# Sixteen C rows of a selective scan: stored in DRAM and loaded to 128 partitions, in place of matmul spreads

### Which function is being tuned?

```python
x_dbl = jnp.einsum('bkdl,kcd->bkcl', xs, x_proj_weight)
dts, Bs, Cs = jnp.split(x_dbl, [R_RANK, R_RANK + N_STATE], axis=2)
...
def step(h_prev, t):
    x_t, dt_t, B_t, C_t = t
    dA = jnp.exp(dt_t[..., None] * A)
    dBx = (dt_t * x_t)[..., None] * B_t[:, :, None, :]
    h = dA * h_prev + dBx
    y = jnp.einsum('bkdn,bkn->bkd', h, C_t)
    return (h, y)
```

### Which lines change?

`rest` holds the fp32 rows of B and C, 16 and 16 for each of four directions. The C rows are stored from there to DRAM, four stores of 64 KB for an image, and each state's row is loaded from DRAM to the 32 partitions of each direction (512 KB for a state), all on SyncE's queue. States 0 and 1 of image 0 stay with TensorE and ScalarE. `rows` and the regrouping loads hold B alone. The copies that overwrite `rest` wait for the stores, and the loads of image 1 wait until the old row has been used for the last time.

```diff
+            for o in range(DIRS):
+                sp.dma_start(d["rows"][m, o], rest[32 * o + NS:32 * o + 2 * NS, :]).then_inc(rest_stored, 16)
+            sp.wait_ge(rest_stored, 16 * DIRS * (m + 1))
+        def load_c(m, n):
+            sp.dma_start(c_rep[:, n, :], d["rows"][m, :, n].unsqueeze(1).broadcast_to([DIRS, 32, L])).then_inc(c_loaded[n], 16)
...
-            for g in (0, 2, 1, 3):
+            for g in range(NS // GROUP):
                 sp.dma_start(rows[:, m, g, :], d["parts"][m]...[g]).then_inc(rows_loaded[m][g], 16)
+        store_rows(0)
+        for n in range(C_DIRECT, DIRECT):
+            load_c(0, n)
         regroup(0)
+        for n in range(DIRECT, NS):
+            load_c(0, n)
         win.load_constants(sp, d)
+        store_rows(1)
         regroup(1)
+        for n in range(NS):
+            sp.wait_ge(weighted, PER_IMAGE - NS + n + 1)
+            load_c(1, n)
...
-    for m in range(B):
-        for n in range(NS):
-            for h in range(2):
-                put(n - AHEAD if m == 0 else (m - 1) * PER_IMAGE + C_AT + n, "C", m, n, h)
+    for n in range(C_DIRECT):
+        for h in range(2):
+            put(n - AHEAD, "C", 0, n, h)
...
             elif kind == "split":
+                act.wait_ge(rest_stored, 16 * DIRS * m)
...
-            if u % DB == 0:
-                pool.wait_ge(evacuated, use_number("C", u // DB, n, 1) + 1)
+            if t < C_DIRECT:
+                pool.wait_ge(evacuated, use_number("C", 0, n, 1) + 1)
+            elif u % DB == 0:
+                pool.wait_ge(c_loaded[n], 16 if n < C_DIRECT else 16 * (u // DB + 1))
```

More of the change, by code:

```diff
@@ L817, in _ @@
                     sp.dma_start(dst[:, :], d[name]).then_inc(sc.loaded, 16)
-                sp.dma_start(sc.pick[:, 0:2 * DIRECT, :], d["pick"]).then_inc(sc.loaded, 16)
+                sp.dma_start(sc.pick[:, 0:DIRECT + C_DIRECT, :], d["pick"]).then_inc(sc.loaded, 16)
                 sp.dma_start(sc.sel_f32, d["sel"].rearrange("p n m -> p (n m)")).then_inc(sc.loaded, 16)
@@ L1010 @@
 DIRECT = 6
+C_DIRECT = 2
 SPLIT_AT = (0, 1)
 RAW_AT, XS_AT = 6, (8, 9)
-C_AT = 36
 MERGE_AT, TOKENS_AT = (10, 14), (4, 5)
@@ L1117, in scan_tiles @@
     t.rest, t.left, t.part = sb("rest", [P, L]), sb("left", [P, L]), sb("part", [P, 3, L], BF16)
-    t.rows = sb("rows", [SROWS, B, 2 * NS // GROUP, L], BF16)
+    t.rows = sb("rows", [SROWS, B, NS // GROUP, L], BF16)
     t.c_rep = sb("c_rep", [P, NS, L])
@@ L1137, in selective_scan @@
              "mid_ready", "parts_ready", "exp_ready", "b_full", "multiplied", "scanned", "weighted", "last_weighted", "skip_ready", "summed",
-             "y_ready", "y_last_ready", "ds_ready", "parts_stored", "split_done", "raw_done", "xs_done", "rest_ready")
+             "y_ready", "y_last_ready", "ds_ready", "parts_stored", "rest_stored", "split_done", "raw_done", "xs_done", "rest_ready")
     (sel_ready, a_exp, a_ready, filled, full, evacuated, dt_ready, xs_ready, dx_ready, high_ready, left_ready,
      mid_ready, parts_ready, exp_ready, b_full, multiplied, scanned, weighted, last_weighted, skip_ready, summed,
-     y_ready, y_last_ready, ds_ready, parts_stored, split_done, raw_done, xs_done, rest_ready) = map(ph.sem, names)
-    rows_loaded = [[ph.sem(f"rows_loaded{m}{g}") for g in range(2 * NS // GROUP)] for m in range(B)]
+     y_ready, y_last_ready, ds_ready, parts_stored, rest_stored, split_done, raw_done, xs_done, rest_ready) = map(ph.sem, names)
+    rows_loaded = [[ph.sem(f"rows_loaded{m}{g}") for g in range(NS // GROUP)] for m in range(B)]
+    c_loaded = [ph.sem(f"c_loaded{n}") for n in range(NS)]
     quadrant = lambda o: slice(32 * o, 32 * o + 32)
@@ L1152, in _, with store_rows @@
     def _(sp):
+        def store_rows(m):
+            if m:
+                sp.wait_ge(evacuated, use_number("split", m, 0, 1) + 1)
+            else:
+                sp.wait_ge(rest_ready, 2)
+            for o in range(DIRS):
[3 more added lines that the diff above has]
+            sp.dma_start(c_rep[:, n, :], d["rows"][m, :, n].unsqueeze(1).broadcast_to([DIRS, 32, L])).then_inc(c_loaded[n], 16)
         def regroup(m):
@@ L1170, in use, with pick, spread @@
             return bounce[n % BOUNCES]
[L1172 to L1175, removed]
+        def pick(out, slot, h):
+            return nc.tensor.matmul(out, sc.pick[:, slot, :], rest[:, half(h)], start=True, stop=True)
+        def spread(out, m, n, h):
+            g = n // GROUP
             if h == 0:
@@ L1226, in fill @@
             for h in range(2):
-                last = spread(inputs[t % 2][:, half(h)], u // DB, n, 0, h, t < DIRECT)
+                out = inputs[t % 2][:, half(h)]
+                last = pick(out, n, h) if t < DIRECT else spread(out, u // DB, n, h)
             last.then_inc(b_full, 1)
@@ L1235, in turn @@
             elif kind == "C":
-                spread(out[:, :], m, n, 1, h, m == 0 and n < DIRECT).then_inc(full, 1)
+                pick(out[:, :], DIRECT + n, h).then_inc(full, 1)
             elif kind == "split":
@@ L1314, in turn @@
             if kind == "C":
-                if m:
-                    act.wait_ge(weighted, m * PER_IMAGE - NS + n + 1)
                 out(src[:, :], c_rep[:, n, half(h)], ACT.Copy).then_inc(evacuated, 1)
             elif kind == "split":
+                act.wait_ge(rest_stored, 16 * DIRS * m)
                 out(src[:, :], rest[:, half(h)], ACT.Copy).then_inc(evacuated, 1)
@@ L1330, in turn @@
                 rows = slice(0, P if h else C)
+                act.wait_ge(rest_stored, 16 * DIRS * B)
                 out(src[rows, :], rest[rows, half(h)], ACT.Copy).then_inc(evacuated, 1)
@@ L1967, in declare @@
     d["parts"] = nc.dram_tensor("scratch_parts", [2, 3, P, L], BF16, kind="Internal").ap()
+    d["rows"] = nc.dram_tensor("scratch_rows", [B, DIRS, NS, L], F32, kind="Internal").ap()
     d["out"] = nc.dram_tensor("out", [B, L, C], F32, kind="ExternalOutput").ap()
@@ L2113, in lay_out @@
         put(name, v[C:], 1)
-    wbc, sel, pick = np.zeros((C, P), f), np.zeros((3, DIRS, GROUP, GROUP, P), f), np.zeros((P, 2, DIRECT, P), f)
+    wbc, sel, pick = np.zeros((C, P), f), np.zeros((3, DIRS, GROUP, GROUP, P), f), np.zeros((P, DIRECT + C_DIRECT, P), f)
     xp, dp = np.zeros((RANK, DIRS, C), f), np.zeros((RANK, DIRS, C), f)
@@ L2120, in lay_out @@
         wbc[:, r0:r0 + 2 * NS] = proj[RANK:].T
-        for kind in range(2):
-            for n in range(DIRECT):
-                pick[r0 + NS * kind + n, kind, n, r0:r0 + 32] = 1.0
+        for n in range(DIRECT):
+            pick[r0 + n, n, r0:r0 + 32] = 1.0
+        for n in range(C_DIRECT):
+            pick[r0 + NS + n, DIRECT + n, r0:r0 + 32] = 1.0
         for n in range(GROUP):
@@ L2136, in lay_out @@
         "ltpe": ltpe_bands(),
-        "wbc": wbc, "xp": xp, "dp": dp, "pick": pick.reshape(P, 2 * DIRECT, P), "ds4": p["L2_conv_Ds"].reshape(DIRS, C).T, "sel": sel.reshape(SROWS, GROUP, P),
+        "wbc": wbc, "xp": xp, "dp": dp, "pick": pick, "ds4": p["L2_conv_Ds"].reshape(DIRS, C).T, "sel": sel.reshape(SROWS, GROUP, P),
         "lnw": p["L2_conv_ln_weight"][None], "lnb": p["L2_conv_ln_bias"][None],
```

### Where does the old version spend its time?

One profiled execution on the slowest core, in us unless ns is written; L12 is line 12 of the kernel. 1 busy time (PEld: TensorE's weight loads), 2 busy tenths in 40 slices (PEclk: granted clock), 3 DMA queues, 4 the chain that ended last, 5 costly groups with the idle time before them and its releaser, 6 DMA issues.

```text
span 785.9 us, 10787 instructions; the slowest of 8 cores (776.6 to 785.9 us)
## 1 busy us (share of the span) xinstructions
PE 641.0 (82%) x4314; PEld 338.0 (43%) x4314; DVE 540.7 (69%) x786; ACT 321.9 (41%) x464; POOL 315.6 (40%) x172
## 2 busy tenths in 40 slices
PE   0956479998738899979859979999869989798885
PEld 0655356665528343323323323223223237556664
DVE  3549635421484188898998899989999872866532
ACT  1258013321380477645346664335333401444341
POOL 4024022210000075768865767756776542221001
PEclk9975569985967799998999999999998998959969
DMA  7720340000103030001100000000001000000000
GB/s 160 212 51 4 90 141 1 0 1 18 48 5 79 0 105 1 0 1 40 40 1 1 0 0 1 1 1 1 0 0 26 1 0 1 2 1 12 12 1 20
DMA packets 18915, 21.20 MB, mean 27 GB/s; under 512 B 14841, under 2 KB 16082, under 8 KB 17938
## 3 DMA queue, kind: packets, MB, share of 16 engines
q1 hardware_dynamic: 18866, 20.52, 10.0%
HBM read 16.55 MB, written 3.96 MB: 26 GB/s over the span
## 4 chain that ended last, share of the span: by engine, by line
PE 38%; DVE 15%; issue 10%; ACT 3%; POOL 1%; DVEq 0%; ACTq 0%
PE s_banks L1219 12%; DVE s_banks L1403 6%; PE s_banks L1183 6%; PE s_banks L1201 4%; PE s_banks L1178 3%; DVE s_state L1409 3%; PE s_banks L1174 2%; PE s_banks L1717 1%; PE s_banks L1690 1%; PE s_banks L197 1%; PE s_banks L1711 1%; DVE s_c_rep L153 1%; ACT s_c_rep L1309 1%; DVE w_peak L1850 1%; PE s_banks L1661 1%
## 5 line engine op out<-in xcount | busy, mean ns | idle before, releaser
L1463 POOL TENSOR_TENSOR s_state<-s_state,s_c_rep 128x1024 f32<-128x1024 f32 x95 | 226.0, 2381 | 113.4 <-DVE s_state L1409 112.1
L1409 DVE TENSOR_TENSOR_SCAN s_state<-s_decay,s_banks 128x1024 f32<-128x1024 f32 x96 | 219.5, 2287 | 3.6 <-ACT s_decay L1309 0.3
L1219 PE MATMUL s_banks<-s_state,ident 128*128 128x512 f32 x384 | 189.5, 621 | 0.0
L1309 ACT ACTIVATE s_decay<-s_dt,s_a_neg 128x1024 f32<-128x1024 f32 x96 | 109.4, 1146 | 100.2 <-DVE s_state L1409 100.0
L1403 DVE TENSOR_TENSOR s_banks<-s_dx,s_banks 128x1024 f32<-128x1024 f32 x96 | 116.5, 1213 | 27.8 <-PE s_banks L1178 21.0
L1219 PEld LDWEIGHTS s_banks<-s_state,ident 128*128 128x128 f32 x384 | 73.2, 197 | 111.3 <-issue 88.9
L1178 PE MATMUL s_banks<-s_rows,s_sel 96*128 96x512 bf16 x232 | 67.1, 389 | 36.8 <-DVE s_state L1409 36.8
L1178 PEld LDWEIGHTS s_banks<-s_rows,s_sel 96*128 96x128 bf16 x232 | 20.3, 99 | 101.1 <-DVE s_state L1409 63.5
L145 POOL TENSOR_TENSOR w_w_n_rstd<-w_w_n_var,minus_half 128x4 f32<-128x4 f32 x12 | 12.2, 1014 | 75.9 <-DVE w_w_n_var L140 75.9
L1309 ACT ACTIVATE s_c_rep<-s_banks 128x512 f32<-128x512 f32 x64 | 35.0, 591 | 16.3 <-PE s_banks L1178 11.5
L1447 POOL TENSOR_TENSOR s_left<-s_rest,s_part 128x1024 f32<-128x1024 f32 x2 | 4.3, 2130 | 81.1 <-ACT s_part L1309 81.1
(11 more groups left out here) (221 smaller groups left out, 917.9 us busy)
## 6 DMA issues: line engine op xcount, KB each, us to landing
tw_chunk<-in_tw SPq DMA_DIRECT2D x5, 1152.0 KB, 16.1
tw_chunk<-in_tw SPq DMA_DIRECT2D x2, 1536.0 KB, 26.1
scratch_parts<-s_part SPq DMA_DIRECT2D x2, 768.0 KB, 3.5
s_rows<-scratch_parts SPq DMA_DIRECT2D x8, 192.0 KB
x<-in_x SPq DMA_DIRECT2D x2, 384.0 KB, 3.9
scratch_mix<-b_acc SPq DMA_DIRECT2D x3, 256.0 KB, 3.0
mix_sum<-scratch_mix SPq DMA_DIRECT2D x3, 256.0 KB, 3.9
scan_y<-in_pick SPq DMA_DIRECT2D x1, 768.0 KB, 5.2
```

What stands on the lines that cost most here:

```text
L1219: last = nc.tensor.matmul(ysum[:, half(h)], k.ident[:, :], state[:, t % RING, half(h)], start=(n == 0), stop=(n == NS - 1))
L1309: return nc.scalar.activation(dst, src, *a, **kw)
L1409: nc.vector.tensor_tensor_scan(state[:, t % RING, :], decay[:, t % DECAYS, :], inputs[t % 2][:, :], 0.0, ALU.mult, ALU.add).then_inc(scann ...
L1463: nc.gpsimd.tensor_tensor(state[:, t % RING, :], state[:, t % RING, :], c_rep[:, n, :], ALU.mult).then_inc(weighted, 1)
```

### How fast was the old version?

| | |
|---|---|
| median of 3 runs | 791.62 us (786.2 to 793.13) |
| the profiled execution | 787.67 us, span of its slowest core 785.9 us |
| spans of the eight cores | 776.6 to 785.9 us |
| first and last start of the 96 multiplications by B on VectorE | 275.1 and 632.9 us |
| busy share of the span: TensorE, VectorE, ScalarE, GpSimd | 82%, 69%, 41%, 40% |
| ScalarE copies into `c_rep` | 64, 35.0 us, 591 ns each |
| DMA engines | 10.0% of the span, 20.52 MB |

### What happened to the run time?

The kernel is slower: 807.81 us, median of 4 runs (805.99 to 810.97), against 792.16 us before. Two of the four runs (809.5 and 810.97) fell in a slower state of the chip, and every ratio in this text goes by the other runs, here 806.12 and 805.99 us.

A forecast was written before the change was run, and what follows sets the result against it. VectorE's scan was taken to set the pace, starved for 27.8 us. Of 10.6 us idle during C spreads, 1.3 to 2 off each stretch and a little for remaining gaps left 6.5 us gain: 785 us, between 777 and 794.

The forecast's parts named there:

- VectorE sets the pace where it is fed: In the scan, VectorE's multiplication and scan follow each other at once; it starves only for late spreads of B, 27.8 us.
- ScalarE's copies are worth nothing by themselves: In the scan, removing 35 us of ScalarE copies gains nothing except through B spreads delayed by C spreads.
- the C spreads cost VectorE 6 to 8 us: In TensorE's queue, C spreads stand ahead of the next B; removing them was to save 6 to 8 us, say 6.5.
- two stretches of C spreads: While image 0's and then image 1's C rows are spread, VectorE was counted idle for 10.6 us in all.
- the next unit's projections: TensorE work sharing both stretches of C spreads, claimed to cause 1.3 to 2 us of the loss in each.
- a C row takes 2.3 us: On SyncE's queue, a 512 KB C row was to load in 2.3 us, at the rate of the parts' store.
- B's rows land near 295 us: Behind 2 MB of C rows, regrouped B was to land near 295 us, before tile 6 wants it at about 297.
- later C rows come faster than a tile passes: In image 0's loads after regrouped B, each further C row was to arrive in less than one tile's time.
- image 1's rows have time enough: Image 1's C row loads were claimed to have many tiles of time before use.
- The strongest way to the other side: One-row loads to 32 partitions at half rate: B some 10 us late, GpSimd waits, about 800 us; no separate chance given.

### Why was the prediction wrong?

The forecast was a gain, 785 us with a range of 777 to 794; the kernel lost 1.9% (ratio 1.0191), and its scan grew from 357.8 to 367.7 us in the mean of the cores. The main cause is that each load of a C row ran on about a quarter of the DMA engines. Its source has four directions as the outer dimension and 32 copies of a row as the inner one; with it the 16 engines were busy to 0.26 and moved 103 GB/s, 5.08 us for each row of 512 KB, while VectorE needs a row every 3.45 us in image 0's first unit. With the same bytes loaded by four DMAs, each of 32 copies of one direction's row, the engines were busy to 0.96 and more, moved 238 to 244 GB/s, the scan took 346.0 us, and the kernel was no slower than before (785.71 us, ratio 0.9969). With two DMAs of two directions each, the share was 0.13, the rate 51 GB/s, and the kernel took 919.43 us.

The Trainium skill, in "DMA: Bandwidth & Descriptors", section "Rules for kernel authors", says that a small outermost dimension confines a whole DMA to as many engines at most, and that a multiple of 16 belongs there; these traces agree, with shares of 0.13, 0.26 and 0.96 for 2, 4 and 32.

Step by step:

- **That VectorE sets the pace where it is fed, and that ScalarE's copies are worth nothing by themselves**, held. The changed kernel rid ScalarE of 60 copies of 591 ns and got slower, by VectorE's wait for B.
- **That the C spreads cost VectorE 6 to 8 us** held as a mechanism and was sized too low. With each row loaded by four DMAs, VectorE's wait before its multiplication fell from 27.8 to 16.1 us, by 11.7. Of the loss in each of the two stretches of C spreads, 1.3 to 2 us had been put down to the next unit's projections, which share them. Without C spreads the projections cost less: VectorE was busy for 9.9 of 10 us all through image 0's stretch, and in image 1's it lost about 0.8 us (busy for 9.30 and 9.72 us at 420 to 440 us, against those 9.9).
- **That a C row takes 2.3 us and B's rows land near 295 us** is the step that failed. (Four rows at that rate are 9.3 us and not 9.4; nothing hangs on it.) The rate came from the store of B's parts, 768 KB in 3.5 us, and that store's outermost dimension is the 128 partitions. It was carried over to a load whose source has 4 there, as if a rate belonged to bytes alone. The row took 5.08 us. The store of the parts stood behind four such rows: it landed after 21.7 us, at 306 us, 1.7 us after the fourth row, and VectorE waited 8.61 us for B.
- **That later C rows come faster than a tile passes** fell with it, and this alone is enough for the loss: with B's parts stored and loaded ahead of every C row, the wait of 8.61 us was gone and the kernel took 807.52 us all the same, since VectorE then waited, by way of TensorE's sum, for GpSimd and its C rows.
- **That image 1's rows have time enough** held. With image 1's rows alone loaded at 103 GB/s, the scan was 5.2 us shorter than before, and VectorE was busy for 9.71 of 10 us where it had 7.04.
- **The strongest way to the other side** named the outcome: loads at half the rate, B's rows late, GpSimd waiting for the last rows of image 0, 800 us. It put the rate down to loads of one row to 32 partitions, and that was not the cause: four loads of just that form ran at 238 to 244 GB/s. Slower by over 1% was given a chance of 0.15, which was too small; the diff shows the pattern of 4 times 32, and no row of the profile before had a load of that form to price it by.

One loss was not thought of at all: what the scan gains, the windowed attention behind it gives back. With four DMAs for a row the scan was 11.8 us shorter, but the kernel only about 2.4 us (ratio 0.9969, and its interval reaches 1). From the last multiplication by B to the end of a core, the mean over eight cores of one execution was 147.2 us before, 149.7 with the change, 152.6 with image 1's rows alone, 155.6 with four DMAs for a row; so 8.4 of the 11.8 us were given back there. Nothing was edited there. The windows of one core, core 6, behind the scan, before and then with the change, show the difference (15 us each, counted from the last multiplication; the figure ahead of the DMA share is the granted clock, 1.00 for 2.4 GHz and 0.50 for 1.2 GHz):

```profile
638.50:653.50 15.00, 13.46 (x37) 4.21 (x35) 10.24 (x34) 1.23 (x3) 6.40 (x5) 1.00 0.00 1
653.50:668.50 15.00, 13.39 (x104) 10.94 (x106) 3.34 (x15) 4.29 (x9) 3.00 (x3) 1.00 0.00 1
668.50:683.50 15.00, 11.95 (x186) 8.12 (x183) 13.21 (x45) 6.42 (x17) 2.02 (x2) 1.00 0.01 2
683.50:698.50 15.00, 13.52 (x174) 9.52 (x172) 12.54 (x49) 4.91 (x15) 4.02 (x4) 0.77 0.01 2
698.50:713.50 15.00, 13.03 (x142) 8.58 (x140) 10.37 (x37) 7.34 (x19) 4.99 (x5) 1.00 0.01 2
```

```profile
645.90:660.90 15.00, 13.47 (x37) 4.20 (x35) 10.24 (x34) 1.22 (x3) 6.40 (x5) 1.00 0.00 1
660.90:675.90 15.00, 13.46 (x63) 11.13 (x64) 0.89 (x8) 4.30 (x9) 1.01 (x1) 0.66 0.01 1
675.90:690.90 15.00, 13.12 (x158) 9.37 (x156) 11.39 (x39) 3.38 (x8) 4.03 (x4) 0.82 0.01 2
690.90:705.90 15.00, 15.00 (x127) 10.13 (x126) 7.82 (x27) 3.69 (x11) 3.01 (x3) 0.50 0.00 0
705.90:720.90 15.00, 14.10 (x121) 10.05 (x121) 11.28 (x41) 5.26 (x14) 2.95 (x3) 0.50 0.01 3
```

The first 15 us are alike on every engine. Then the clock falls early and for long in the second case, and in these windows only once and briefly in the first (0.77), at the same work, and this stage, which TensorE fills, takes 158.4 us in place of 143.6. Over the 40 cores of the kernel before, the change, and the kernels with four DMAs for a row, with B sent first and with image 1's rows alone, the length of the stage goes with its mean granted clock: 143.5 to 143.7 us at 0.94, 146.6 to 148.1 at 0.90 to 0.92, 158.3 to 158.7 at 0.79 to 0.81, 162.5 at 0.77. No core of the kernel before was at 0.81 or less, two with the change and five with four DMAs for a row. The other runs fit: over nine runs with four DMAs the mean granted clock of all cores was 0.878 and their mean span 776.9 us, over 13 of the kernel before 0.892 and 779.6. With the change, cores 0 and 6 differ in the same way (146.6 and 158.4 us), so it is not the C rows that bring it about directly. What decides where the clock falls, and why it fell more often behind a shorter scan, was not tried and stays open. Of the 18.4 us by which the span of the slowest core grew with the change, the stage accounts for 5.4.

### What carries over to other kernels?

Price a DMA by its pattern, not by its bytes: read the outermost dimension on both sides, and take the rate from a transfer with the same one. A broadcast from DRAM laid out as 4 x 32 ran at 103 GB/s, and cut into four of 32 at about 240. When a stream of loads feeds a loop, compare the time for one load with the time for one step, and look at what stands behind the stream on the same queue; putting that in front moved the wait here and didn't remove it. And a gain in one stage is only a gain of the kernel if the next stage keeps its clock: compare that stage by windows counted from its own start.

### What did the runs show of the hardware?

- Engine for engine the narrow loads were the faster ones: 0.26 of 16 engines at 103 GB/s and 0.13 at 51 are about 25 GB/s for each busy engine, 0.99 at 244 about 15 (rate divided by share times 16). So nearly four times the busy share brought 2.4 times the rate; why the wide loads are slower for each engine was not tried.
- SyncE's issue grows long behind slow loads. Ten loads of 512 KB took 37.07 us to issue, 3.7 us each, while the loads ran at 103 GB/s; the 40 loads of 128 KB that replaced them took 19.77 us, 0.5 us each. The single store of B's parts took 5.73 us to issue behind four C rows and 0.38 us ahead of them.
- Loads at 238 to 244 GB/s into the buffer that GpSimd reads did not slow the scan: VectorE was busy for 9.9 of 10 us, and GpSimd's multiplications beside them (300 to 330 us) took 2,361 ns in the median, against 2,359 in the same stretch of the kernel before.
